# Attention in front of an expert FFN: two heads in eight evicted by ScalarE with the sign turned, and side work moved to other heads

## The edit

Of each eight heads, heads 0 and 4 are evicted by ScalarE, as `-1 * turned`, and GpSimd then applies min(., 0) to them in place. The value weights and biases of those heads are negated once at the start, and so is their column of ones, so that both the product and the denominator keep their sign. Several pieces of side work on ScalarE, VectorE, TensorE and GpSimd go to other slots, and the pairs of normalising activations are split over two slots. The helpers `normalise` and `residual` now do one of their two row tiles in a call; `rows_in`, `rows_ffn` and `rows_after` hold the waits that stood ahead of them.

```diff
+    NEGATED = (0, 4)
+
+    def kept_by_dve(b, h, j):
+
+        return (UH - len(NEGATED)) * (2 * b + h) + sum(i not in NEGATED for i in range(j + 1))
+
+    def kept_by_act(b, h, j):
+
+        return len(NEGATED) * (2 * b + h) + sum(i in NEGATED for i in range(j + 1))
...
-        pool.memset(v[:, :, :, DH:DH + 1], 1.0).then_inc(const_set, 1)
+        pool.memset(v[:, :, :, DH:DH + 1], 1.0).then_inc(ones_set, 1)
+        pool.wait_ge(ones_set, 1)
+        for j in NEGATED:
+            last = pool.memset(v[:].rearrange("p c (h j) x -> p (c h) j x", j=UH)[:, :, j, DH:DH + 1], -1.0)
+        last.then_inc(const_set, 1)
...
+        def guard(b, h, j):
+            if j not in NEGATED:
+                return
+            wait(pool, negated_ready, kept_by_act(b, h, j))
+            pool.tensor_scalar(probsT[j], probsT[j], 0.0, -INF, ALU.min, ALU.max).then_inc(negated_guarded, 1)
...
                 last.then_inc(v_ready, 1)
+                guard(b, 0, 0)
...
                 pool.tensor_tensor(tiles, tiles, u[:], ALU.add).then_inc(x1_ready, 1)
+            if live(0):
+                guard(b, 0, 4)
+            if live(2) or live(-2):
+                in_roots(b, live)
             if live(-1):
                 add_residual(b - 1)
-            if live(2) or live(-2):
-                in_roots(b, live)
+            if live(0):
+                guard(b, 1, 0)
             if live(-1):
                 after_roots(b - 1)
...
                 pool.tensor_tensor(ctx_lo[:], ctx_raw[:], ctx_hi[:].bitcast(F32), ALU.subtract).then_inc(ctx_ready, 1)
+            if live(0):
+                guard(b, 1, 4)
...
+        def keep_negated(b, h, j):
+            wait(act, probsT_full, head(b, h, j) + 1)
+            wait(act, pv_full, 2 * (2 * b + h) + j // 4 - 1)
+            act.activation(probsT[j], turned[j % 2], ACT.Copy, scale=-1.0).then_inc(negated_ready, 1)
...
+                        if j - 1 in NEGATED:
+                            keep_negated(b, h, j - 1)
+                    if at == (0, 0) and live(-2):
+                        rows_after(p2, 1)
+                    if at == (0, 1) and live(-3):
+                        wait(act, x2T_full, p3 + 1)
+                        act.activation(x2T_hi[:, :, col(p3 * S, S)], turn, ACT.Copy).then_inc(x2T_hi_ready, 1)
                     if at == (0, 2) and live(-1):
                         copy_z(p, 1)
-                    if at == (1, 0) and live(1):
-                        keep_v(n)
                     if at == (0, 3) and live(1):
                         turn_high(n)
                     if at == (0, 4) and live(-1):
-                        residual(p)
-                    if at == (0, 5) and live(1):
+                        residual(p, 0)
+                    if at == (0, 5) and live(-1):
+                        residual(p, 1)
+                    if at == (0, 7) and live(1):
                         qk_high(n, 0)
                     if at == (0, 7) and live(-3):
                         wait(act, lgT_full, p3 + 1)
                         wait(act, lg_full, p3)
                         wait(act, z_full, cap(2 * b, 2 * B))
                         act.activation(lgT, back[:, 0, :], ACT.Copy).then_inc(lgT_ready, 1)
+                    if at == (1, 1) and live(2):
+                        rows_in(n2, b, 0)
                     if at == (1, 2) and live(0):
                         copy_z(b, 0)
-                    if at == (1, 3) and live(1):
+                    if at == (1, 2) and live(1):
+                        keep_v(n)
+                    if at == (1, 3) and live(2):
+                        rows_in(n2, b, 1)
+                    if at == (1, 5) and live(1):
                         qk_high(n, 1)
-                    if at == (1, 4) and live(-2):
-                        wait(act, in_root_done, ROOT_STEPS * (b - FIRST + 1))
-                        wait(act, x2T_full, p2)
-                        wait(act, z_full, cap(2 * b + 1, 2 * B))
-                        wait(act, lg_full, b - 2)
-                        normalise(xhat2, lambda i: tile_of(x1, p2, i), FFN_IN, xhat2_ready)
-                    if at == (1, 6) and live(-1):
-                        wait(act, after_root_done, ROOT_STEPS * b)
-                        wait(act, x1_ready, p)
-                        normalise(u, lambda i: t[:, i, :], AFTER, u_ready)
-                    if at == (1, 5) and live(2):
-                        wait(act, in_root_done, ROOT_STEPS * (b - FIRST + 1))
-                        wait(act, xT_full, n2)
-                        normalise(xhat, lambda i: tile_of(x1, n2, i), X_IN, xhat_ready)
-            if live(-2):
-                wait(act, x2T_full, p2 + 1)
-                act.activation(x2T_hi[:, :, col(p2 * S, S)], turn, ACT.Copy).then_inc(x2T_hi_ready, 1)
...
+        dve.wait_ge(b_loaded, 16 * 5)
+        for j in NEGATED:
+            for columns in (staged[2], u[0:2, 0:1, :]):
+                part = columns.rearrange("p c (h j d) -> p c h j d", h=2, j=UH)[:, :, :, j, :]
+                last = dve.tensor_scalar(part, part, -1.0, None, ALU.mult)
+        last.then_inc(v_signed, 1)
+        dve.wait_ge(v_signed, 1)
...
-                    if live(0):
+                    if live(0) and j not in NEGATED:
                         keep_turned(b, h, j)
+                    if (h, j) == (0, 1) and live(-3):
+                        batch = col(p3 * S, S)
+                        wait(dve, x2T_hi_ready, p3 + 1)
+                        dve.tensor_tensor(x2T_lo[:, :, batch], turn, x2T_hi[:, :, batch].bitcast(F32), ALU.subtract).then_inc(x2T_lo_ready, 1)
                     if (h, j) == (0, 3) and live(1):
                         turn_low(n)
                     if (h, j) == (0, 4) and live(-1):
                         norm_z(p, 1)
-                    if (h, j) == (0, 5) and live(1):
+                    if (h, j) == (0, 7) and live(1):
                         qk_low(n, 0)
...
-                    if (h, j) == (1, 1) and live(-1):
+                    if (h, j) == (1, 2) and live(-1):
                         wait(dve, t_ready, p + 1)
                         wait(dve, after_root_done, ROOT_STEPS * (p - 1) + STATS_READ)
                         statistics(AFTER, lambda i: t[:, i, :], after_stat_done)
-                    if (h, j) == (1, 3) and live(1):
+                    if (h, j) == (1, 5) and live(1):
                         qk_low(n, 1)
                     if (h, j) == (1, 4) and live(0):
                         norm_z(b, 0)
-            if live(-2):
-                batch = col(p2 * S, S)
-                wait(dve, x2T_hi_ready, p2 + 1)
-                dve.tensor_tensor(x2T_lo[:, :, batch], turn, x2T_hi[:, :, batch].bitcast(F32), ALU.subtract).then_inc(x2T_lo_ready, 1)
...
-            wait(pe, probsT_ready, head(b, h, j) - 1)
+            before = (b, h, j - 2) if j > 1 else (b, 0, j + UH - 2) if h else (b - 1, 1, j + UH - 2)
+            if before[2] in NEGATED:
+                wait(pe, negated_ready, kept_by_act(*before))
+            else:
+                wait(pe, probsT_ready, kept_by_dve(*before))
...
-            wait(pe, probsT_ready, head(b, h, 4 * g) + 4)
+            wait(pe, probsT_ready, kept_by_dve(b, h, 4 * g + 3))
+            wait(pe, negated_guarded, kept_by_act(b, h, 4 * g + 3))
...
-                    if (h, j) == (0, 1) and live(1):
+                    if (h, j) == (0, 2) and live(1):
                         wait(pe, xhat_ready, n + 1)
                         wait(pe, qk_lo_ready, 2 * n)
                         wait(pe, x2T_lo_ready, b - 2)
                         turn_tiles(xhat, xT_full)
-                    if (h, j) == (0, 4) and live(1):
+                    if (h, j) == (0, 5) and live(1):
                         wait(pe, xT_lo_ready, n + 1)
                         project(n, 0)
-                    if (h, j) == (0, 7) and live(1):
+                    if (h, j) == (1, 0) and live(1):
                         wait(pe, qk_lo_ready, 2 * n + 1)
                         values(n)
-                    if (h, j) == (1, 1) and live(1):
+                    if (h, j) == (1, 3) and live(1):
                         wait(pe, v_raw_ready, n + 1)
                         project(n, 1)
...
-                    if (h, j) == (1, 5) and live(-2):
+                    if (h, j) == (1, 7) and live(-2):
```

More of the change, by code:

```diff
@@ L136, in attention @@
     z_stored = [sem(f"z_stored{h}") for h in range(2)]
-    bias_zero, bias_split, b_parts_set, bias_turned, bias_set, tiny_set = (sem(n) for n in (
-        "bias_zero", "bias_split", "b_parts_set", "bias_turned", "bias_set", "tiny_set"))
+    ones_set, bias_zero, bias_split, b_parts_set, bias_turned, bias_set, tiny_set = (sem(n) for n in (
+        "ones_set", "bias_zero", "bias_split", "b_parts_set", "bias_turned", "bias_set", "tiny_set"))
     gate_set, const_set, in_root_done, after_root_done, xb_ready, x1_ready, v_pos_done, v_ready, ctx_hi_done, ctx_ready = (sem(n) for n in (
@@ L144, in attention @@
```

(55 more changed lines are left out.)

## The computation

```python
# x: (16, 256, 256); context: (16, 256, 256); 16 heads of 16 columns
def xattn(encoded, decoded):
    q, k, v = (split_heads(m @ W.T + b) for m, W, b in ((decoded, Wq, bq), (encoded, Wk, bk), (encoded, Wv, bv)))
    qk = einsum('bhqd,bhkd->bhqk', q, k)
    attn = softmax(qk, axis=-1)              # no scaling
    z = einsum('bhqk,bhkd->bhqd', attn, v)
    return layernorm(merge_heads(z) + decoded) * gamma + beta

x = x + xattn(context, layernorm(x))
# ffn: logits against 8 gates, cut at a k-th value of all logits;
# y = gelu(x @ w1[e].T + b1[e]) @ w2[e].T + b2[e], summed over e with the gates
x = x + ffn(layernorm(x))
```

## The kernel as it stood

| | |
|---|---|
| time, median of 3 (range) | 1954.05 us (1953.09 to 1955.73) |
| the profiled execution: time, span | 1952.72 us, 1950.9 us |
| busy over the span: TensorE, VectorE, ScalarE, GpSimd | 95%, 59%, 35%, 20% |
| instructions | 35312 |

### Its profile

How to read it: one execution, slowest core, us unless ns; L and a number is a source line. 1 busy time by engine, 2 the same in 40 slices (tenths; PEclk the granted TensorE clock), 3 DMA queues, 4 the chain that set the end, 5 groups by cost and what they waited for, 6 DMA issues and landing times.

```text
span 1950.9 us, 35312 instructions
## 1 busy us (share of the span) xinstructions
PE 1849.9 (95%) x12939; PEld 1649.1 (85%) x12939; DVE 1149.1 (59%) x2280; ACT 688.0 (35%) x1301; POOL 391.0 (20%) x683
## 2 busy tenths in 40 slices
PE   4999999895899999999999999999999999999998
PEld 3777777773788899999999999999999999999997
DVE  4999999994776654544444444444444445444444
ACT  2777777774222222222222222222222222222222
POOL 4456555655000301101100110011011001100000
PEclk9999999997899999999999999999999999999999
DMA  4776666772000200100010001001000100000000
GB/s 87 94 106 100 99 103 95 102 90 63 4 1 1 87 1 0 43 1 1 0 43 1 1 0 44 1 0 43 1 1 0 43 1 1 0 1 12 22 22 33
DMA packets 75863, 65.65 MB, mean 34 GB/s; under 512 B 38138, under 2 KB 67172, under 8 KB 73700
## 3 DMA queue, kind: packets, MB, share of 16 engines
q1 hardware_dynamic: 75748, 64.13, 18.2%
HBM read 30.46 MB, written 8.39 MB: 20 GB/s over the span
## 4 chain that ended last, share of the span: by engine, by line
PE 73%; DVE 1%; ACT 0%; issue 0%; DVEq 0%; ACTq 0%
PE psum L1008 36%; PE psum L995 36%; DVE stage L951 0%; DVE h_hi L897 0%; ACT h_raw L831 0%; PE psum L1035 0%; DVE h_lo L899 0%; PE psum L1055 0%; DVE w_lo L871 0%; ACT w_hi L823 0%; DVE x L907 0%; PE psum L1045 0%; DVE bit L945 0%; DVE tried L947 0%; DVE accept L941 0%
## 5 line engine op out<-in xcount | busy, mean ns | idle before, releaser
L831 ACT ACTIVATE h_raw<-psum,b 128x512 f32<-128x512 f32 x512 | 351.9, 687 | 1084.7 <-PE psum L995 1084.7
L897 DVE CAST h_hi<-h_raw 128x512 fp32r<-128x512 f32 x512 | 224.0, 437 | 691.9 <-ACT h_raw L831 688.5
L1008 PE MATMUL psum<-w_hi,h_hi 128*128 128x256 f32 x2048 | 575.7, 281 | 2.0 <-DVE h_lo L899 2.0
L1008 PE MATMUL psum<-w_hi,h_lo 128*128 128x256 f32 x2048 | 575.0, 281 | 0.0
L1008 PE MATMUL psum<-w_lo,h_hi 128*128 128x256 f32 x2048 | 574.6, 281 | 0.0
L995 PE MATMUL psum<-x2T_hi,w_hi 128*128 (+1 forms) x1024 | 409.1, 399 | 4.9 <-DVE w_lo L871 4.9
L1008 PEld LDWEIGHTS psum<-w_lo,h_hi 128*128 128x128 f32 x2048 | 390.7, 191 | 19.1
L1008 PEld LDWEIGHTS psum<-w_hi,h_hi 128*128 128x128 f32 x2048 | 384.4, 188 | 26.1 <-DVE h_lo L899 3.2
L995 PE MATMUL psum<-x2T_lo,w_hi 128*128 (+1 forms) x1024 | 404.9, 395 | 0.0
L995 PE MATMUL psum<-x2T_hi,w_lo 128*128 (+1 forms) x1024 | 398.7, 389 | 0.0
L1008 PEld LDWEIGHTS psum<-w_hi,h_lo 128*128 128x128 f32 x2048 | 384.4, 188 | 0.0
(11 more groups left out here) (159 smaller groups left out, 1477.7 us busy)
## 6 DMA issues: line engine op xcount, KB each, us to landing
qk_stk<-qk_hi SPq DMA_DIRECT2D x32, 256.0 KB, 4.7
qk_stk<-qk_hi SPq DMA_DIRECT2D x64, 128.0 KB, 5.9
qk_stk<-qk_lo SPq DMA_DIRECT2D x64, 128.0 KB, 6.2
stage<-in_w1T SPq DMA_DIRECT2D x8, 1024.0 KB, 4.8
stage<-in_w2T SPq DMA_DIRECT2D x8, 1024.0 KB, 6.9
x<-in_x SPq DMA_DIRECT2D x16, 256.0 KB, 2.7
ctx_raw<-in_ctxT SPq DMA_DIRECT2D x16, 256.0 KB, 3.7
z_rows<-z SPq DMA_DIRECT2D x32, 128.0 KB, 3.6
```

The source lines that it names most:

```text
L831: act.activation(h_raw[j % 2][:], h_bank[j % HB], ACT.Gelu_apprx_tanh, bias=b1_now[s][:, j:j + 1]).then_inc(gelu_done, 1)
L897: dve.tensor_copy(h_hi[j % HN][:], h_raw[j % 2][:]).then_inc(h_hi_done, 1)
L1008: last = pe.matmul(y_bank[y][:, c, :], a[j % HN][:, tok], m[s][:, j, :], start=(j == 0 and i == 0 and c % 2 == 0), stop=(j == JC - 1 and i ...
```

## Timing with the edit

The kernel now needs 1.5% more time.

| | before | after |
|---|---|---|
| time, median of 4 (range) | 1954.87 us (1953.09 to 1955.73) | 1983.65 us (1981.95 to 1985.77) |
| ratio, 95% interval | | 1.0149 (1.0131 to 1.0167) |
| span of the profiled execution | 1950.9 us | 1984.0 us |
| first matmul of the experts | at 494.4 us | at 526.2 us |
| one batch, 150 to 350 us | 26.6 us | 28.75 us |

The change made the kernel 29 us slower, where 22 us faster was forecast. It all lies in the attention part. The time of a batch is read from the timeline as the distance between TensorE's transposes of `xhat`, which come once a batch; it repeats within 0.1 us from about 150 us on.

The account below looks back on a forecast made before the run. VectorE was taken to bound attention; once relieved, TensorE would, capping the gain at 2.6 us a batch. Taking 1.5 us a batch, 24 us, less 2 us for signs and x2T copy, gave 1932 us; range 1917 to 1952 us.

Parts of the forecast that it names:

- VectorE bounds, and relieving it by 2.7 us a batch lets TensorE set the pace.: Attention part: four evictions fewer bring VectorE from 25.2 to 22.5 us a batch, leaving TensorE fullest with 24.1 us.
- the forecast gain: Attention batches: at most 2.6 us each, 41 us in 16; 1.5 us each, 24 us, was expected.
- ScalarE gets 0.6 us four times a batch; GpSimd 0.62 four times.: Attention batch: four copies bring ScalarE from 20.3 to 22.7 us, four guards bring GpSimd from 15.7 to 18.2.
- The moves put one or two heads more between matmuls and copies, which should shorten the waits.: Attention side work: ScalarE's waits of 21.0 and 13.5 us in 200 before copies with unfinished matmuls should shorten.
- GpSimd in order holds up attend and the next batch, about 1964 us.: Guards queue behind GpSimd's residual or roots, delaying attend: 2 us lost a batch against 1.5 won; slower had 0.11.
- The experts are untouched; the signs at the start and the later x2T copy cost 2 us.: Outside the attention batches: no change in the experts; value-weight signs at the start and x2T copy in the drain cost 2 us.

## Afterwards

### Why the prediction failed

The prediction forecast 1932 us, 22 us faster; the kernel took 1983.65 us, 29 us slower than the 1954.87 us of before.

**The main cause.** The moves of the side work make the whole loss. With the moves alone and no head negated the kernel took 1984.66 us. They set two results too close to their readers. The low part of q and k is written by VectorE in slot (0,7) instead of (0,5), its reader on TensorE, the value matmuls, went only from (0,7) to (1,0), and these now wait 1.34 us a batch. ScalarE normalises the first tile of `xhat` at (1,1) instead of (1,5), while VectorE's statistics stayed at (0,6) with GpSimd's roots (the inverse square roots of the norms) behind them, and it waits 1.5 us a batch with the exponentials of the next heads behind it. The second wait lies hidden behind the first: with only the first taken away the kernel took 1992.08 us, 8 us more, of which four falls of TensorE's clock made about 6. With both taken away, by moves of one or two slots, the kernel took 1960.14 us and a batch 27.15 us instead of 28.75; with the projections, the value matmuls and their evictions back at the slots of before it took 1959.56 us. What is left of the loss, 5 us, is about as much as the negation alone costs in the order of before (1959.87 us); that it is the same 5 us isn't shown.

**"VectorE bounds, and relieving it by 2.7 us a batch lets TensorE set the pace."** This step failed, and the forecast gain with it. VectorE was 47.2 us busy in 50, but its evictions of heads 0 and 4 were not what set the pace. With most of these two evictions left out, which relieved VectorE by 1.9 us a batch, and nothing given to another engine, the kernel took 1952.99 us, a ratio of 0.9992 (0.9982 to 1.0001), and a batch stayed at 26.6 us. In the trace of before the pace comes mostly from TensorE and ScalarE in turn: once a batch TensorE worked 14.3 us without a gap, from the projections to slot (1,4), and from there ScalarE ran 7.2 us without one. The forecast gain was to come out of TensorE's idle time, 2.6 us a batch by its sum. But 1.95 us of that were waits for ScalarE's exponentials (1.37 us at once, behind the normalised rows of slot (1,4)), and with most of the two evictions left out they stayed the same to 0.1 us. Only 0.49 us was a wait for VectorE, for the low part of the turned x, and it stands behind the evictions of heads 1 to 3 and not of 0 and 4. The Trainium skill, "Perfetto Trace Analysis", section "Identifying the Most-Contended Engine", takes the engine with the highest occupancy as the one to optimise first, and occupancy as a fair measure for VectorE; for the evictions taken away here the measurement goes against it. The Trainium skill, "Perfetto Trace Analysis", section "Optimization Strategy", says that a kernel can have several regimes, between which the most-contended engine changes. The trace agrees, by the stretches of 14.3 us of TensorE and 7.2 us of ScalarE.

**"ScalarE gets 0.6 us four times a batch; GpSimd 0.62 four times."** Both right, 0.616 us each. But the sum took ScalarE's 22.7 us of 26.7 as room. The negation alone made the kernel 5 us slower, 1959.87 us, since one of the four copies fell into the gapless stretch and pushed it by 0.48 us a batch, and there was no gain to set against it.

**"The moves put one or two heads more between matmuls and copies, which should shorten the waits."** They did: the wait of the q and k copies fell from 21.0 to 1.3 us in 200, and that of the v copy from 13.5 to nothing. It brought no gain. The other half of the step was not looked at: what lies behind each moved copy and how far its own reader moved. The distances on one side grew out of those on the other.

**"GpSimd in order holds up attend and the next batch, about 1964 us."** The forecast named this as the strongest way to a loss, and it isn't what happened. In the changed kernel `attend` did not wait for a guard. ScalarE did wait for GpSimd's roots, but not through GpSimd's order: GpSimd itself stood idle for 5.1 us before the roots, until VectorE's statistics were there. With the projections, the value matmuls and their evictions back at their old slots, `attend` did wait for a guard, about 1 us a batch. The price was too small as well: 1964 us against 1983.65.

**"The experts are untouched; the signs at the start and the later x2T copy cost 2 us."** The first matmul of the experts came 31.8 us later and the span grew by 33.1 us, so the experts are as before to 1.3 us. The 2 us did not show: with the signs, the very first transposes of `xhat` came at 22.16 us instead of 21.91, and the drain, from the end of the last head's transposes to the first matmul of the experts, took 35.6 us instead of 36.2.

### What to carry to other kernels

An engine that is 95% busy need not set the pace: look at how long others wait for it and which of its instructions stand ahead of those waits, and if in doubt take just the work that the change would move away from it without giving it to anyone, as one run did here. In a kernel of fixed slots, a move of a producer is judged by the distance to its next reader on every engine and not only by the wait in front of it; write down for each moved piece the slot of its input and of its reader, before and after. One wait can lie hidden behind another, so taking away the visible one alone can bring nothing or worse.

### What the runs showed of the hardware

In the kernel with only the wait for `qk_lo` taken away (1992.08 us), TensorE's granted clock fell to half, from 2.4 to 1.2 GHz, once in each of four batches between 144 and 240 us. Ahead of it TensorE had waited 1.25 and 0.90 us for exponentials, one head apart. The projections behind it started 0.21 us apart instead of 0.12:

```profile
206.38 0.41 PE L625 MATMUL psum<-xT_hi,wq_hi 128*128 128x256 f32 x1
206.60 0.41 PE L625 MATMUL psum<-xT_lo,wq_hi 128*128 128x256 f32 x1
206.81 0.41 PE L625 MATMUL psum<-xT_hi,wq_lo 128*128 128x256 f32 x1
```

A batch with such a fall took 30.5 us, one without 29.0, in the same kernel and with the same order of work; so a fall behind such waits costs 1.5 us more than the waits themselves. It need not follow: in a later batch TensorE waited 1.25 and 0.91 us at the same place, and the clock stayed whole. What decides between the two isn't shown. The Trainium skill, "TensorE: Matmul & The Clock Gate", section "What's actually happening", has the two levels of 1.2 and 2.4 GHz. The trace agrees: read in steps of half a microsecond from 202 to 212 us, the granted clock is 1.00 or 0.50 except in the two steps in which it changes.
